# A wait for landed gathers behind every second batch, in a graph layer on one core

**Profile.** How to read it: one execution, slowest core, us unless ns; L and a number is a source line. 1 busy time by engine, 2 the same in 40 slices (tenths; PEclk the granted TensorE clock), 3 DMA queues, 4 the chain that set the end, 5 groups by cost and what they waited for, 6 DMA issues and landing times.

```text
span 5655.0 us, 43194 instructions
## 1 busy us (share of the span) xinstructions
PE 1953.6 (35%) x10963; PEld 1792.1 (32%) x10963; DVE 2902.7 (51%) x4875; ACT 1228.3 (22%) x2163; POOL 3058.6 (54%) x3229
## 2 busy tenths in 40 slices
PE   3445333333333333333333333333333333333333
PEld 3434232333233233332232233233223333333333
DVE  2223555555465455555555455555545555555555
ACT  1222222222222222222222122222222222222222
POOL 4335555555555555555555555555555555555554
PEclk8667565665565666565666566666665555655655
DMA  4443343444444443343444334434433434444443
GB/s 142 113 114 109 121 129 122 126 126 124 125 127 127 125 125 122 123 127 120 125 128 124 123 120 131 126 121 127 128 119 119 133 118 128 134 122 120 124 127 91
DMA packets 320392, 698.18 MB, mean 123 GB/s; under 512 B 126510, under 2 KB 202496, under 8 KB 305397
## 3 DMA queue, kind: packets, MB, share of 16 engines
q0 software_dynamic: 151344, 408.89, 25.0%
q1 hardware_dynamic: 151920, 262.96, 13.9%
q10 hardware_dynamic: 16879, 23.55, 1.5%
HBM read 663.32 MB, written 31.81 MB: 123 GB/s over the span
## 4 chain that ended last, share of the span: by engine, by line
DVE 41%; another core or an unknown queue 40%; issue 9%; PE 5%; ACTq 2%; DVEq 1%; ACT 1%; SPq 1%; DMA 0%; POOL 0%; POOLq 0%
DVE scaled_x L691 8%; DVE diff L670 8%; DVE ps_z L661 6%; DVE logit L678 6%; DVE hot_en L683 4%; PE ps_sum L544 3%; ACTq L375 2%; PE ps_z L527 2%; DVE square L648 1%; DVE rstd L650 1%; DVEq L660 1%; DVE y L727 1%; DVE mix L725 1%; DVE stats L730 1%
## 5 line engine op out<-in xcount | busy, mean ns | idle before, releaser
L511 POOL DMA_INDIRECT arena<-table,src_at x3013 | 2856.6, 948 | 2247.0 <-DVE scaled_x L691 1359.2
L544 PE MATMUL ps_sum<-scaled_x,hot_en 128*128 128x130 f32 x6446 | 1355.8, 393 | 2471.3 <-DVE scaled_x L691 1883.4
L544 PEld LDWEIGHTS ps_sum<-scaled_x,hot_en 128*128 128x128 f32 x6446 | 1266.2, 299 | 2541.5 <-issue 2540.5
L661 DVE TENSOR_TENSOR ps_z<-ps_z,arena 128x896 f32<-128x896 f32 x431 | 476.5, 1106 | 1726.6 <-remote 1632.4
L601 ACT ACTIVATE ps_log<-logit,b_col 128x7 f32<-128x7 f32 x461 | 124.1, 269 | 3968.9 <-DVE logit L678 3387.0
L691 DVE TENSOR_TENSOR scaled_x<-arena,ps_log 128x896 f32<-128x896 f32 x461 | 495.9, 1076 | 174.7 <-ACT ps_log L601 174.7
L670 DVE SCALAR_TENSOR_TENSOR diff<-ps_z,w_rows 128x896 f32<-128x896 f32 x461 | 502.5, 1090 | 108.6 <-PE ps_z L527 56.6
L678 DVE TENSOR_REDUCE logit<-diff 128x7 f32<-128x896 f32 x461 | 497.7, 1080 | 24.7 <-issue 0.5
L586 ACT ACTIVATE away<-dst_rows,neg_ids 126x896 bf16<-126x896 int32 x461 | 474.3, 1029 | 115.0 <-issue 114.6
L683 DVE TENSOR_TENSOR hot_en<-ps_win,rel 128x896 f32<-128x896 f32 x461 | 497.3, 1079 | 0.0
L522 PE MATMUL ps_z<-parts,hot_ne 126*128 126x128 bf16 x3223 | 407.4, 275 | 240.5 <-ACT hot_ne L594 146.4
(11 more groups left out here) (76 smaller groups left out, 853.2 us busy)
## 6 DMA issues: line engine op xcount, KB each, us to landing
dst_rows<-in_dst SPq DMA_DIRECT2D x115, 1764.0 KB
arena<-table,src_at POOLq DMA_INDIRECT x3013
parts<-parts_of SPq DMA_DIRECT2D x461, 31.5 KB
table<-group_rows ACTq DMA_DIRECT2D x25, 500.0 KB
parts_of<-stage SPq DMA_DIRECT2D x116, 96.0 KB
winT<-in_x_cols SPq DMA_DIRECT2D x116, 64.0 KB
window<-in_x SPq DMA_DIRECT2D x116, 64.0 KB
out<-yout SPq DMA_DIRECT2D x116, 64.0 KB
```

What stands on the lines that cost most here:

```text
L511: nc.gpsimd.indirect_dma_start(gath[:, slot_of(g) + t, :], None, table, ids)\
L544: last = nc.tensor.matmul(ps_sum[:, 0:SW], hot_en[:, b, t, :], scaled_x[:, b, t, :], start=(g == 0 and t == 0), stop=(stop and t == tiles_ ...
L661: v.tensor_tensor(ps_z[b][:, 0:n, :], ps_z[b][:, 0:n, :], gath[:, lo:lo + n, 0:F], ALU.subtract).then_inc(z_read, 1)
```

**Starting point.**

- median of 3 runs: 5688.39 us (5680.76 to 5702.73)
- the profiled execution, its time: 5656.82 us
- its span: 5655.0 us
- DVE busy: 2902.7 us, 51% of the span
- POOL busy: 3058.6 us, 54%
- PE busy: 1953.6 us, 35%
- ACT busy: 1228.3 us, 22%
- gather queue (q0): 408.89 MB, 25.0% of 16 engines' span
- hardware queue (q1): 262.96 MB, 13.9%

**Computes.**

```python
theta = x[dst] - x[src]
w = sigmoid(relu(theta @ W1 + b1) @ W2 + b2)
agg = segment_sum(w * theta, dst, num_segments=n_nodes)
indeg = segment_sum(ones((dst.shape[0], 1)), dst, num_segments=n_nodes)
x = layernorm(x + agg + indeg * (x @ W4 + b4))
```

**Modification.** From the third batch on, ahead of each batch with an even number, POOL also waits until all gathers of the batch before it have landed. The increment of `pool_gate` behind it carries the wait, as elsewhere in the function. Nothing else is changed.

```diff
                 if g >= RB:
                     pool.wait_ge(scaled, g - RB + 1)
                     pool.sem_inc(pool_gate, 1)
+                if g % 2 == 0 and g:
+                    pool.wait_ge(gathered[(g - 1) % RB], landed(g - 1))
+                    pool.sem_inc(pool_gate, 1)
                 for t in range(tiles_of(g)):
                     ids = bass.IndirectOffsetOnAxis(ap=src_at[:, g * BT + t:g * BT + t + 1], axis=0)
```

**Estimate beforehand.** The prediction took a POOL-DVE cycle to bound the steady part: 17.5 us issue plus 4.9 us drain per two batches, 11.2 instead of 11.85 us each, saves 280 us over 430 batches, 5688 - 280 = about 5400 us, between 5250 and 5690.

**Effect.** The kernel now needs 6.4% less time.

| | before | after |
|---|---|---|
| median | 5693.07 us of 10 runs | 5331.42 us of 9 runs (5297.59 to 5359.85) |
| span of the profiled execution | 5655.0 us | 5330.5 us |
| ratio of the times | | 0.9364, 95% interval 0.9339 to 0.9389 |
| bursts of gathers in the steady part | 155: 92 of 21, 45 of 14, 15 of 28 | 225: 205 of 14, 18 of 7 |
| time inside bursts | 3737 us | 3745 us |

The change makes the kernel 6.4% faster. The lower rows are counted from the two traces, from 530 us on. A burst is a run of POOL's gathers with no gap over 2.2 us. A hold is time in which DVE has the data for the subtraction `ps_z <- ps_z, arena` of a batch and doesn't start it: DVE is free, PE's last matmul into `ps_z` has ended (the profile models these ends), and the last of the batch's 4-byte completion packets on the gather queue has gone.

A forecast was written before the change was run, and what follows sets the result against it.

The forecast's parts named there:

- POOL and DVE bound the steady part by a cycle, at 11.85 us a batch of which 8.75 is issue: Steady part: not bytes but a POOL-DVE cycle bounds it; 3.1 us per batch is pause, mostly waiting for DVE's scaled_x.
- Two batches take 17.5 us of issue and 4.9 us of drain, 11.2 us a batch, which saves 280 us: POOL's steady part after the change: 22.4 us per two batches instead of 11.85 us each, over 430 batches.
- DVE waits for something remote and gets it 3.8 to 4.6 us after POOL's last gather, so that is the drain: DVE's long waits before the change: their ends after POOL's last gather were taken to size the drain, 3.8 to 4.6 us.
- the forecast's own example: DVE's 21.2 us remote wait, ending 4.6 us after POOL's last gather ended (3050.17 to 3054.80).
- DVE's operations run while POOL issues, so their 6 us leave the cycle: After the new pause, DVE's five operations on a batch overlap POOL's renewed issue, taking 6 us out of the cycle.
- one microsecond more of drain costs 215 us: POOL's new pause after every second batch: the drain is the uncertain term, one microsecond of it worth 215 us.
- Slower if the newest gathers land late because the row loads hold them up: POOL's new pause: drain 7.4 us, a pair 24.9 us, about 5950 us in all; slower by over 0.5% had chance 0.15.

**Why the sum came out and the picture behind it was half wrong.**

The main cause first. The kernel before issues its gathers in bursts of mostly 21, one in 1.25 us. While a burst goes on, PE's signal that a batch is ready comes late to DVE, although PE has long finished the batch and its gathers have landed. DVE is held 108 times for over 2 us, 1723 us in all, and in 100 of these the count of PE's semaphore `z_ready` comes right ahead of DVE's start, a median of 21.3 us after PE's last matmul of the batch. POOL meanwhile runs out of free buffers and pauses for 8.8 us on average, until DVE comes free and has got to its next `scaled_x`. The change cuts the bursts to 14 gathers, by a pause that ends with the landing, in under 3 us in 129 of 224 cases. POOL's pauses fall from 1350 to 1022 us, the span by 324.5 us, and the median time from 5693.07 to 5331.42 us (ratio 0.9364, interval 0.9339 to 0.9389).

That it is the pace of the gathers, and neither the landing nor the break, is shown by runs, each with its ratio to the kernel before on its own chip. With a wait that is met already the ratio is 0.9981. With a free pause of 2.6 us in place of the landing it is 0.9394, with a free pause of 3.4 us 0.9249, and with no pause at all but the gathers slowed to one in 1.58 us it is 0.9322, with 24 us of holds left instead of 1723 and PE's signal within 0.2 us of its last matmul in every record.

Point by point:

- "POOL and DVE bound the steady part by a cycle, at 11.85 us a batch of which 8.75 is issue": right. POOL's time inside bursts is the same to 0.2% in both kernels (3737 and 3745 us), and only the pauses moved.
- "Two batches take 17.5 us of issue and 4.9 us of drain, 11.2 us a batch, which saves 280 us": right in its sum. The steady part took 11.11 us a batch and saved 0.74 x 430 = 318 us; the forecast was 5400 us, 69 us above the median measured. But the 4.9 us is a mean of two things. The landing takes 2.6 us where the forecast had 3.8 to 4.6. The other pauses, 79 of over 4 us with 637 us in all, are mostly (about 70 of 79) waits for `scaled_x`, which the forecast had leave the cycle. The two errors cancel by luck: 1022 us in 224 pauses is 4.6 us each.
- "DVE waits for something remote and gets it 3.8 to 4.6 us after POOL's last gather, so that is the drain": this step failed. It took a late signal of PE for a late landing. The batch in the forecast's own example had landed at 3025.44 us and was subtracted at 3054.80; PE had finished its side at 3029.96, and its signal counted up at 3054.77. A "remote" wait whose batch was issued 30 us earlier should have been held against the landing of that batch.
- "DVE's operations run while POOL issues, so their 6 us leave the cycle": right only where DVE isn't held. The change still has 188 holds with 1622 us, since its short pauses bring the pace to just 1.42 us a gather, and at that pace PE's signals are still late. One microsecond more behind the landing leaves 148 us of holds, and the ratio falls to 0.9091, on a chip where a free pause as short as the change's left 1343 us. The forecast, that one microsecond more of drain costs 215 us, has the wrong sign there.
- "Slower if the newest gathers land late because the row loads hold them up": the mechanism exists. With the landing wait behind every batch, 99 of 427 pauses begin within 7 us of the 1764 KB load of `dst_rows` and take over 4.5 us instead of 2.6, and the kernel is slower than before on that chip (ratio 1.0537). Behind every second batch it did not turn the result.

What stays open is what the gathers pile up in, and why it holds PE's signals. It is not the fetching of instructions: 84 of the 108 holds have no packet of the instruction queues in them, and none has one that starts in its last 3 us. Every execution here was timed with its span and clock recorded, so the runs don't tell whether the recording has a part in it either.

**What to carry to other kernels.**

When an engine seems to wait for a DMA, hold the end of the wait against the landing of that very transfer, and against the moment at which each of its semaphores counted up: if the data were there long before, shortening transfers won't help, and slowing the stream that holds the signals up may. Here slowing the issue of small indirect gathers from one in 1.25 us to one in 1.5 to 1.6 us made the kernel 7 to 9% faster, whether by a pause or by filler work. And a wait for a landing is not of fixed price: put behind every batch it mostly cost 2.6 us, but about once in four batches, behind a large load on the other queue, over 4.5 us, and the kernel got slower.

**What the runs showed of the hardware.**

While gathers go out at one in 1.25 us, 128 rows of 1 KB each, PE's semaphores count up late: 255 of 368 records of `z_ready` come over 2 us after a matmul's end, and with the gathers 1.58 us apart none of 378 does. SP, which has no part in the gathers, goes slow as well. Its register instruction ahead of the loads of `parts`, in the line view (ns min/median/max), before:

```profile
L423 SPq FUSED_REGOPS  x461: 2/51/1416, 49.0 to 5624.8; - x154
```

With the gathers 1.58 us apart:

```profile
L426 SPq FUSED_REGOPS  x461: 37/46/245, 46.0 to 5236.2; - x154
```

The median hardly moves, but the longest goes from 1416 to 245 ns. The gather queue carried 51,568 packets of 4 bytes for 3,223 gathers, 16 each. The Trainium skill, "DMA: Bandwidth & Descriptors", section "Why a DMA increments its semaphore by 16 and not by 1", says that for a DMA issued from GpSimd all 16 engines post the increment, whatever the shape; the trace agrees with its 16. At one gather in 1.42 us that is one increment in 0.09 us, an estimate from these rows.

One place where events could pile up is named by the Trainium skill, "NOTIFIC — the notification-queue block", section "7.1 Overflow: three behaviours, one of which stalls the engine": the block that writes the timestamped records holds its producers back, inside, rather than lose a record. No run here shows that this is what holds PE's signals and SP.
